# Four fp32 weight chunks at the head of a fused four-layer kernel: no bf16 split for their products, and another order of splitting

## The diff under test

Chunks 0 to 3 of the first MoE are multiplied in fp32 straight from staging: the up-projections take the fp32 transposed activations, the down-projections the fp32 gated ones, with neither high nor low halves. Their staging buffers are theirs alone; the other 21 chunks go round in six. The halves of the four are still made for the second MoE: chunks 0 and 1 first, 2 and 3 behind chunk 24, and VectorE splits none. The down-projections of chunks 0 to 2 come three chunks behind their up-projections. In the first MoE VectorE and ScalarE each copy one half of the transposed activations, and the logits come ahead of all weight products. The identity and the gate are loaded by ScalarE's queue, the exponents of the power operation are set in SBUF instead of loaded. Warm products: 16 for 11 at the start, 3 new ones ahead of the logits, 12 for 15 at the layer norms.

```diff
@@ -35,10 +36,11 @@
 CH = SC + E * I // P
 CW = 3 * D
 STAGES = 10
-EARLY = 4
-BY_VECTOR = 1
-WARM_LN = 15
-WARM_START = 11
+DIRECT = 4
+SPLIT = [0, 1, *range(DIRECT, CH), 2, 3]
+WARM_LN = 12
+WARM_START = 16
+WARM_WEIGHTS = 3
...
+        def stage(c):
+
+            return c if c < DIRECT else DIRECT + (c - DIRECT) % (STAGES - DIRECT)
+
+        def landed(eng, c):
+            eng.wait_ge(ld_w[stage(c)], 16 * (1 if c < DIRECT else (c - DIRECT) // (STAGES - DIRECT) + 1))
+
         def is_split(eng, c, part=3):
 
-            if c == BY_VECTOR:
-                eng.wait_ge(vector_split, 1)
-            else:
-                eng.wait_ge(w_lo_done, 3 * (c - (c > BY_VECTOR)) + part)
+            eng.wait_ge(w_lo_done, 3 * SPLIT.index(c) + part)
...
             pool.wait_ge(ln_var, S.place + 1)
-            nc.gpsimd.tensor_tensor(rstd[:, 0:n], var_eps[:, 0:n], c_("minus_half")[:, 0:n], ALU.pow).then_inc(ln_root, 1)
+            nc.gpsimd.tensor_tensor(rstd[:, 0:n], var_eps[:, 0:n], powers[:, 0:n], ALU.pow).then_inc(ln_root, 1)
...
-        def moe_vector(dve, S, ready, order=range(NT), split_high=lambda: None, split_low=lambda: None):
+        def moe_vector(dve, S, ready, order=range(NT), direct=0):
             ln_vector(dve, S, x, ready, order=order)
-            split_high()
-
-            for n, k in enumerate((1, 0)):
-                dve.wait_ge(S["tp"], k + 1)
-                if n:
-                    dve.wait_ge(S["xhi"], 1)
-                nc.vector.tensor_copy(tile(xTf, k, SEQ), moe_psT[k][:, 0:SEQ]).then_inc(S["xtf"], 1)
+
+            if direct:
+                take_xT(nc.vector.tensor_copy, dve, S, moe_psT, 0)
+            else:
+                for n, k in enumerate((1, 0)):
+                    dve.wait_ge(S["tp"], k + 1)
+                    if n:
+                        dve.wait_ge(S["xhi"], 1)
+                    nc.vector.tensor_copy(tile(xTf, k, SEQ), moe_psT[k][:, 0:SEQ]).then_inc(S["xtf"], 1)
...
                 dve.wait_ge(S["h_free"], n + 1)
+                if SLOTS <= n < SLOTS + direct:
+                    dve.wait_ge(S["down"], n - SLOTS + 1)
                 nc.vector.tensor_tensor(g_s[n % SLOTS], u_s[n % (2 * SLOTS)], psC, ALU.mult).then_inc(S["g"], 1)
 
             def gated_low(n):
+                if n < direct:
+                    return
                 s = n % G_SLOTS
-                dve.wait_ge(S["ghi"], n + 1)
+                dve.wait_ge(S["ghi"], n + 1 - direct)
...
-        def moe_scalar(act, S, split):
-
+        def moe_scalar(act, S, split=lambda n: None, direct=0):
             nc.scalar.preload_act_table(ACT.Sigmoid)
-            split(range(0, 1))
+            if direct:
+                take_xT(act_copy, act, S, moe_psT, 1)
+            split(1)
             for k in range(KT):
+                if direct:
+                    act.wait_ge(S["xtf"], KT)
+                    nc.scalar.activation(tile(xT_hi, k, SEQ), tile(xTf, k, SEQ), ACT.Copy).then_inc(S["xhi"], 1)
+                    continue
                 act.wait_ge(S["tp"], k + 1)
                 if k:
                     act.wait_ge(S["xtf"], 1)
                 nc.scalar.activation(tile(xT_hi, k, SEQ), moe_psT[k][:, 0:SEQ], ACT.Copy).then_inc(S["xhi"], 1)
-            split(range(1, EARLY))
+            split(1)
             act.wait_ge(S["logits"], 1)
             nc.scalar.activation(score[:, :], psG[:, 0:NT * E], ACT.Sigmoid).then_inc(S["score"], 1)
             nc.scalar.preload_act_table(ACT.Silu)
...
                 act.wait_ge(S["up"], n + 1)
                 nc.scalar.activation(silu_s[n % SLOTS], h1(n), ACT.Silu).then_inc(S["silu"], 1)
 
             def high(n):
+                if n < direct:
...
             silu(0)
             for n in range(SC):
                 silu(n + 1)
                 high(n)
-                split_for(n)
+                split(1)
             for n in range(SC + 1, SC + AHEAD):
                 silu(n)
-                split_for(n - 1)
+                split(1 + (n % 2))
             for n in range(SC, CH):
                 if n + AHEAD < CH:
                     silu(n + AHEAD)
                 high(n)
-                split_for(n + AHEAD - 1)
-
-        def moe_tensor(pe, S):
-
-            ln_tensor(pe, S, moe_psT, warm=WARM_LN if S.place else 0)
+                split(1)
+
+        def moe_tensor(pe, S, direct=0):
+
+            ln_tensor(pe, S, moe_psT, warm=0 if direct else WARM_LN)
...
+            def up_direct(c):
+                landed(pe, c)
+                for k in range(KT):
+                    for m in range(2):
+                        at = slice(m * D + k * P, m * D + (k + 1) * P)
+                        mm = nc.tensor.matmul((h1(c), h3(c))[m], w_stage[stage(c)][:, at], tile(xTf, k, SEQ), start=(k == m == 0),
+                                              stop=(k == KT - 1), skip_group_check=True)
+                mm.then_inc(S["up"], 1)
+
+            def down_direct(c):
+                if c < SC:
+                    pe.wait_ge(S["h_free"], c + 1)
+                else:
+                    pe.wait_ge(S["g"], c - SC + 1)
+                for q in range(NT):
+                    mm = nc.tensor.matmul(psY[q], tile(g_s[c % SLOTS], q, P), w_stage[stage(c)][:, 2 * D:], start=(c == 0),
+                                          stop=False)
+                mm.then_inc(S["down"], 1)
...
             def up(c):
+                if c < direct:
+                    return up_direct(c)
                 is_split(pe, c, 2)
+                if c == direct:
+                    pe.wait_ge(S["xlo"], KT)
...
             def down(c):
+                if c < direct:
+                    return down_direct(c)
                 is_split(pe, c)
-                pe.wait_ge(S["glo"], c + 1)
+                pe.wait_ge(S["glo"], c + 1 - direct)
...
-            first_up()
+            if direct:
+                keep_warm(WARM_WEIGHTS, src=zeros)
+                logits()
+                up(0)
+            else:
+                first_up()
             for c in range(CH):
                 if c:
                     up(c)
+                if direct and SC <= c < 2 * SC:
+                    down(c - SC)
                 if c == COMB_AT:
                     pe.wait_ge(S["comb"], 1)
                     for q in range(NT):
                         mm = nc.tensor.transpose(tile(psC, q, P), tile(comb, q, P), ident)
                     mm.then_inc(S["combT"], 1)
-                if c >= LAG:
+                if c >= LAG + (SC if direct else 0):
                     down(c - LAG)
...
-            sp.dma_start(cf[:, 0:FIRST], cf_in[:, 0:FIRST]).then_inc(ld_ident, 16)
             for c in range(CH):
                 if c >= STAGES:
-
-                    is_split(sp, c - STAGES)
-                sp.dma_start(w_stage[c % STAGES], wall_in[c]).then_inc(ld_w[c % STAGES], 16)
-                if c == 0:
-                    sp.dma_start(gate[:, :], gate_in).then_inc(ld_gate, 16)
+                    is_split(sp, c - (STAGES - DIRECT))
+                sp.dma_start(w_stage[stage(c)], wall_in[c]).then_inc(ld_w[stage(c)], 16)
...
-            pool.wait_ge(ld_ident, 16)
+            nc.gpsimd.memset(powers[:, 0:NT], -0.5).then_inc(powers_set, 1)
+            nc.gpsimd.memset(powers[:, NT:2 * NT], 0.5).then_inc(powers_set, 1)
+            pool.wait_ge(powers_set, 2)
             ln_pool(pool, moe[0])
-            for n, c in enumerate(c for c in range(CH) if c != BY_VECTOR):
+            for n, c in enumerate(SPLIT):
                 pool.wait_ge(w_hi_done, n + 1)
                 for m in range(3):
                     at = slice(c * CW + m * D, c * CW + (m + 1) * D)
-                    nc.gpsimd.tensor_tensor(w_lo[:, at], tile(w_stage[c % STAGES], m), w_hi[:, at],
+                    nc.gpsimd.tensor_tensor(w_lo[:, at], tile(w_stage[stage(c)], m), w_hi[:, at],
...
+            rest = iter(SPLIT)
+
+            def split(n):
+
+                for c in itertools.islice(rest, n):
+                    landed(act, c)
+                    nc.scalar.activation(w_hi[:, c * CW:(c + 1) * CW], w_stage[stage(c)], ACT.Copy).then_inc(w_hi_done, 1)
+
+            nc.scalar.dma_start(cf[:, 0:FIRST], cf_in[:, 0:FIRST]).then_inc(ld_ident, 16)
+            nc.scalar.dma_start(gate[:, :], gate_in).then_inc(ld_gate, 16)
+            moe_scalar(act, moe[0], split, DIRECT)
             rope_scalar(act, rope)
-            moe_scalar(act, moe[1], lambda chunks: None)
+            moe_scalar(act, moe[1])
...
-            at = slice(BY_VECTOR * CW, (BY_VECTOR + 1) * CW)
-
-            def split_high():
-                dve.wait_ge(ld_w[BY_VECTOR], 16)
-                link.free(nc.vector.tensor_copy(w_hi[:, at], w_stage[BY_VECTOR]))
-
-            def split_low():
-                link.wait()
-                nc.vector.tensor_tensor(w_lo[:, at], w_stage[BY_VECTOR], w_hi[:, at], ALU.subtract).then_inc(vector_split, 1)
-
-
             nc.vector.memset(zeros, 0.0).then_inc(warm_up, 1)
```

(23 more changed lines are left out.)

## What the kernel has to compute

```python
x = x + 0.5 * moe(layernorm(x))        # 16 experts of 176, 4 of them per token, and a shared one of 352
x = x + rope_attention(layernorm(x))
x = x + 0.5 * moe(layernorm(x))        # the same weights again
x = x + 0.5 * lora_experts(layernorm(x))
x = x + masked_attention(layernorm(x))
x = x + 0.5 * lora_experts(layernorm(x))

def moe(xt):
    scores = sigmoid(xt @ gate_w.T)
    ...                                # 2 of 4 groups, 4 experts, weights normalized
    h1 = einsum('td,eid->tei', xt, W1)
    h3 = einsum('td,eid->tei', xt, W3)
    g = silu(h1) * h3 * combine[:, :, None]
    y = einsum('tei,edi->td', g, W2)
    z = (silu(xt @ Ws1.T) * (xt @ Ws3.T)) @ Ws2.T
    return y + z
```

## Where the time went without the edit

| | before |
|---|---|
| median of 3 runs | 209.09 us (208.52 to 209.33) |
| the profiled execution | 209.41 us |
| its span on the slowest core | 207.6 us |
| PE busy | 188.1 us (91%) |
| DVE, ACT, POOL busy | 140.1, 102.5, 64.1 us |
| granted TensorE clock, median of die 0 and die 1 | 0.960, 0.964 |

### Its profile

One profiled execution on the slowest core, in us unless ns is written; L12 is line 12 of the kernel. 1 busy time (PEld: TensorE's weight loads), 2 busy tenths in 40 slices (PEclk: granted clock), 3 DMA queues, 4 the chain that ended last, 5 costly groups with the idle time before them and its releaser, 6 DMA issues.

```text
span 207.6 us, 4256 instructions; the slowest of 8 cores (205.6 to 207.6 us)
## 1 busy us (share of the span) xinstructions
PE 188.1 (91%) x1612; PEld 142.1 (68%) x1612; DVE 140.1 (67%) x374; ACT 102.5 (49%) x238; POOL 64.1 (31%) x95
## 2 busy tenths in 40 slices
PE   7399699999999998888799999999999999997882
PEld 2187588888886454677559898888876747456640
DVE  2489979666758387998567755546566559788352
ACT  2284938766535038899516342333344104499210
POOL 0489999999950105000010000000001013800010
PEclk9958999999999999999999999999999999999587
DMA  4999987799000000000000000000000000000000
GB/s 94 296 279 366 312 231 168 179 293 315 14 0 3 0 0 2 3 0 3 0 2 3 3 0 0 3 0 2 3 0 0 3 0 0 0 3 0 3 0 27
DMA packets 4772, 13.55 MB, mean 65 GB/s; under 512 B 656, under 2 KB 1296, under 8 KB 4624
## 3 DMA queue, kind: packets, MB, share of 16 engines
q1 hardware_dynamic: 4752, 13.28, 21.7%
HBM read 13.14 MB, written 0.13 MB: 64 GB/s over the span
## 4 chain that ended last, share of the span: by engine, by line
PE 62%; issue 11%; DVE 10%; ACT 7%; POOL 5%; DMA 3%; SPq 1%; POOLq 0%; DVEq 0%; ACTq 0%
PE pp L461 29%; PE pp L496 14%; PE pp L256 7%; POOL w_lo L1234 3%; DMA scratch<-in_wall 3%; ACT scratch L654 2%; ACT scratch L663 2%; PE pp L892 2%; DVE nmax L614 1%; PE pp L265 1%; DVE scratch L620 1%; DVE glo L323 1%; PE pp L775 1%; PE pp L456 1%; PE pp L1201 1%
## 5 line engine op out<-in xcount | busy, mean ns | idle before, releaser
L461 PE MATMUL pp<-xT_hi,w_hi 128*128 128x256 bf16 x200 | 54.9, 278 | 3.7 <-POOL w_lo L1234 2.0
L461 PE MATMUL pp<-xT_hi,w_lo 128*128 128x256 bf16 x200 | 55.1, 278 | 0.7 <-POOL w_lo L1234 0.7
L461 PE MATMUL pp<-xT_lo,w_hi 128*128 128x256 bf16 x200 | 54.9, 280 | 0.0
L1234 POOL TENSOR_TENSOR w_lo<-scratch,w_hi 128x256 bf16<-128x256 f32 x72 | 50.2, 735 | 3.9 <-ACT w_hi L1248 3.9
L249 POOL TENSOR_TENSOR lnt<-lnt,cf 128x2 f32<-128x2 f32 (+1 forms) x6 | 4.1, 680 | 116.7 <-DVE lnt L236 112.0
L419 ACT ACTIVATE silu<-pp 128x256 f32<-128x256 f32 x50 | 19.0, 382 | 35.9 <-PE pp L461 35.7
L311 DVE TENSOR_TENSOR QKT<-silu,pp 128x256 f32<-128x256 f32 x44 | 18.4, 419 | 23.2 <-ACT silu L419 22.7
L496 PE MATMUL pp<-w_hi,ghi 128*128 128x256 bf16 x100 | 27.2, 272 | 0.9 <-DVE glo L323 0.9
L496 PE MATMUL pp<-w_hi,glo 128*128 128x256 bf16 x100 | 27.2, 272 | 0.0
L496 PE MATMUL pp<-w_lo,ghi 128*128 128x256 bf16 x100 | 27.2, 272 | 0.0
L323 DVE TENSOR_TENSOR glo<-g,ghi 128x256 bf16<-128x256 f32 x50 | 26.3, 527 | 0.4
(11 more groups left out here) (170 smaller groups left out, 288.2 us busy)
## 6 DMA issues: line engine op xcount, KB each, us to landing
scratch<-in_wall SPq DMA_DIRECT2D x25, 384.0 KB, 7.0
wm<-in_wmisc SPq DMA_DIRECT2D x1, 2312.0 KB, 13.6
cf<-in_const_f SPq DMA_DIRECT2D x1, 353.0 KB, 6.3
x<-in_x SPq DMA_DIRECT2D x2, 128.0 KB, 2.5
cb<-in_const_bf SPq DMA_DIRECT2D x1, 224.0 KB, 7.2
out<-x_own SPq DMA_DIRECT2D x1, 128.0 KB, 1.7
cf<-in_const_f SPq DMA_DIRECT2D x1, 74.0 KB, 3.5
gate<-in_gate SPq DMA_DIRECT2D x1, 16.0 KB, 5.2
```

The source lines that it names most:

```text
L461: return nc.tensor.matmul((h1(c), h3(c))[m], w[:, at], xs[:, k * SEQ:(k + 1) * SEQ], start=first, stop=last, skip_group_check=(c == 0))
L1234: nc.gpsimd.tensor_tensor(w_lo[:, at], tile(w_stage[c % STAGES], m), w_hi[:, at], ALU.subtract).then_inc(w_lo_done, 1)
```

## Forecast, written ahead of the run

GpSimd's low halves were taken to bound the first MoE. 209.1 - 4.3 (earlier last up-projection) - 0.2 (layer norms) = 204.6 us, taken as 204.9 us for landings and silus holding ScalarE; range 203.4 to 207.6 us.

## Measured

Change in run time: +8.8%.

| | before | changed |
|---|---|---|
| median | 209.21 us (208.52 to 209.51) | 227.55 us (226.08 to 229.27) |
| ratio to before, 95% interval | | 1.088 (1.082 to 1.094) |
| mean granted TensorE clock, range over the eight cores of the profiled execution | 0.957 to 0.979 | 0.840 to 0.855 |
| the first MoE's last product ends | 66.84 us | 71.47 us |
| the second MoE's last product ends | 158.53 us | 174.86 us |

The change is 18.3 us slower. On the slowest core it loses 4.6 us in the first MoE, 2.0 us in the attention, and 9.7 us in the second MoE with its layer norm, whose products the change doesn't touch (174.86 - 158.53 = 16.3 us in all).

A forecast was written before the change was run, and what follows sets the result against it.

The forecast's parts named there:

- two clock levels: First MoE, TensorE: bf16 products take 214 ns each at the half level until 32 us, 109 ns each later.
- 4.3 us gained at the end of the first MoE: First MoE: the last up-projection starts at 56.1 us, 4.3 us earlier, with an unchanged tail behind it.
- The rival that was named: Behind the layer norms: shorter warm runs cause three half-level dips of 6 us, 3 us each; 213.6 us, chance of slower 0.06.
- The price of an fp32 product: First MoE, chunks 0 to 3: four fp32 products of 256 columns take 0.86 us, twelve bf16 ones 1.31 us.
- GpSimd as the bound: First MoE: GpSimd's low halves, 0.681 us each, 2.04 us a chunk, set the pace; last up-projection starts at 56.1 us.
- 1.3 us in all: First MoE: GpSimd waits about 1.3 us for ScalarE's high halves, moving its end from 54.8 to 56.1 us.
- The tail is unchanged.: End of the first MoE, after the last up-projection starts: no change in length, so the 4.3 us gain stays.
- the shorter warm runs: Layer norms: three fewer warm products each give at most 0.1 us in each of four places, 0.2 us in the sum.

## Afterwards

### Why the prediction was wrong

**The main cause.** The forecast was 204.9 us, 4.3 us gained at the end of the first MoE. It reckoned with two clock levels and took the full one for granted where TensorE is dense: that is the step that failed. The four fp32 chunks bring a third: from 12 to 14 us on, all eight cores are granted 0.81, and they keep it until 174 to 178 us, through both MoEs. Twelve bf16 products then take 1.58 us where they took 1.31 us. That is the whole loss: with the same fp32 products on a tile of zeros the clock stayed at 1.00 and the kernel took 209.47 us, ratio 0.996 (0.993 to 0.999); with each fp32 product replaced by four bf16 ones, as long and as dense, the clock stayed too and it took 209.67 us, ratio 0.998 (0.995 to 1.001), while the changed kernel on the same chip took 230.98 us, ratio 1.099 (1.093 to 1.104). With only the small parts of the change (the two loads on ScalarE's queue, the exponents set in SBUF, 16 warm products at the start and 12 at the layer norms) it was 1.004 (1.001 to 1.007).

So the trigger in this place is the fp32 form of the products together with the numbers in them, which is what a limit on current looks like; the current itself is in no trace. What else it takes stays open.

In the kernel before, 16 rows of fp32 products from 71.21 to 76.6 us, behind the first MoE, left all eight cores at 1.00, though in the changed kernel the clock fell 4 to 5 us into such work; there the weight loads and splits run beside it, and whether they have a part wasn't run. With the warm products of before, two cores ran the whole fp32 block at the full clock and kept 1.00 while the other six were in part at the half level, so it isn't a matter of one core alone. And the fp32 chunks made certain, on all cores, what came to a few now and then without them: in 4 of 38 executions of the kernel before two to four cores had a mean clock of 0.80 to 0.90.

The Trainium skill, page TensorE: Matmul & The Clock Gate, section Seeing it yourself, has such a peak-current limiter: 13/16 of the clock, held while the load lasts, not tripped by zeros. The 0.81, the 161 us for which it lasts and the run on zeros agree. It has a whole die limited by dense matmuls on three of its cores; here dense bf16 work on all eight cores left the clock at 1.00 (from 30 to 60 and from 120 to 160 us before, and in 34 of 38 executions no core was below 0.90), and with fewer warm products single pairs of cores had a mean clock of 0.84 to 0.87 beside full ones on the same die. There the measurement decides.

**The rival that was named.** The prediction's way to a slower kernel, given a chance of 0.06, was a clock falling to its half level behind the layer norms, 213.6 us. The fall was of another kind: not from too little work but from too costly work, and it lasted through the stretches without a gap.

**The price of an fp32 product.** The prediction took 0.86 us for the four fp32 products of an up-projection, against 1.31 us for twelve bf16 ones, and read it from eight rows of a line that issues four products. An fp32 product is two rows: in the changed kernel 16 of them are 32 rows and take 7.57 us, 1.89 us a chunk, the last 3 us or so of the 7.57 us at 0.81; on zeros, at the full clock, they take 7.0 us or 1.75 us a chunk, and the two of a down-projection take 0.86 us where six bf16 ones take 0.66 us. The change adds work to TensorE where the prediction saw it taken away. It wasn't what missed the time, for on zeros, at the same length, TensorE still waited for GpSimd behind it and the kernel took 209.47 us; but it filled the gaps with the form that trips the limit.

**GpSimd as the bound.** The prediction had the low halves from GpSimd set the pace of the first MoE, and its last up-projection start at 56.1 us for 60.37 us. In the changed kernel TensorE never waited for GpSimd: at 0.81 it was the slower one. In the run on zeros, where the clock is as predicted, GpSimd did bind, but the last up-projection began at 58.27 us, not at 56.1 us. The low halves start at 9.22 us instead of 8.46 us, and GpSimd waits 2.35 us for chunk 4, which lands at 14.86 us, where 1.3 us in all had been allowed. That is 0.76 us and 1.05 us more than allowed and gives 57.9 us; the rest is a pace of 0.686 us a piece for 0.681 us. The chain of waits on zeros, then the timeline of GpSimd:

```profile
3.52 11.34 DMA scratch<-in_wall
14.86 0.02 issue
14.88 0.85 ACT w_hi L1296
15.73 0.07 issue
15.80 10.97 POOL w_lo L1280 x17
```

```profile
9.22 4.22 POOL L1280 TENSOR_TENSOR w_lo<-scratch,w_hi 128x256 bf16<-128x256 f32 x6 [2.96 <-ACT w_hi L1296]
15.80 47.36 POOL L1280 TENSOR_TENSOR w_lo<-scratch,w_hi 128x256 bf16<-128x256 f32 x69 [2.35 <-ACT w_hi L1296]
```

**"The tail is unchanged."** The tail runs from the start of the last up-projection to the end of the MoE. It grew by 0.7 us: 65.42 - 58.27 = 7.15 us on zeros, 66.84 - 60.37 = 6.47 us before. The halves of chunks 2 and 3 are now made at that time, and GpSimd works until 63.16 us (15.80 + 47.36). The last low half of an activation, a VectorE operation, holds the chain for 0.88 us. On zeros, then before, where GpSimd had ended at 59.9 us:

```profile
60.96 0.88 DVE glo L336
```

```profile
62.89 0.35 DVE glo L323
```

That GpSimd's work beside it is the reason wasn't run by itself.

So of 4.3 us the first MoE kept 1.4 us (it ends at 65.42 us instead of 66.84 us) even with the clock untouched.

**The small parts.** The prediction gave the shorter warm runs 0.2 us of gain. The small parts together, without the fp32 chunks, cost 0.4%. What each of them costs wasn't run; the trace of that run has one core, the slowest, at the half level from 100 to 106 us, but that stretch begins before the 12 warm products at 104.7 us, so they didn't cause it.

### What to carry to other kernels

Changing the form of products can change the clock that is granted, not only the time at a given clock: after moving dense work from bf16 to fp32 on all cores, look at the granted clock of later, untouched stretches first, on every core, and run the same operations on zeros to tell a limit from a schedule. Take the price of an operation from its rows only after counting rows against the products that the code issues. And work moved behind the last use of an engine isn't free: here GpSimd was still at it when the chain's last VectorE operation took 0.88 us instead of 0.35 us.

### What the runs showed of the hardware

- A granted clock of 0.81 beside 0.50 and 1.00. With fp32 products it came on all eight cores in 8 of 8 executions, 3 to 5 us into them in the two traces; with bf16 products of the same length, or zeros, no core fell below a mean of 0.90 in 20 executions. Once there, it lasted 161 us in bf16 work that without them runs at 1.00, and ended in the layer norm behind the second MoE.
- Where the mean clock was low on some cores only, it was by pairs: with fewer warm products cores 4 and 5 stood at 0.865 and 0.851 in one execution and the other six at 0.959 to 1.000. In another, which has a trace, cores 5 and 6 ran the same fp32 products at 1.00 throughout while their partners 4 and 7 were in part at 0.50, and no core was limited.
- An fp32 product of 256 columns is two rows in the trace and costs about as much as four bf16 products: at the full clock 16 take 7.0 us (on zeros), and 64 bf16 ones in their place 7.27 us.
